# A scan mixer between two expert layers: the last products of a batch added on GpSimd, an earlier join, and half tiles at its start

### What is the reference?

```python
x = x + 0.5 * ffn(layernorm(x)); x = x + mixer(layernorm(x)); x = x + 0.5 * ffn(layernorm(x))

# the mixer: 256 channels, 16 states
xb, z = split(x @ in_proj_w)
xb = silu(causal_conv4(xb, conv_w, conv_b))
proj = xb @ x_proj_w                       # dt rank 8, then b (16), c (16)
dt = softplus(proj[..., :8] @ dt_proj_w + dt_proj_b)
state = exp(dt_t * a) * state + dt_t * b_t * u_t      # over time, for each channel and state
y_t   = sum over s of state[:, s] * c_t[s]
y = (y + D_param * xb) * silu(z);  return y @ out_proj_w
```

### What was edited?

The last four products of a batch (states 12 to 15) are added by GpSimd, so 11 transfers are left per batch. The join now comes ahead of the last addition: it waits for states 13 and 14, and the product of state 15 is added to the joined `u`. In the last batch that addition and the gating are done by VectorE in halves. dt, dt*u and the first inject of a batch are made in halves with a signal each, and the first scan waits for the first half alone. The normalisation multiplies the mean by -1 in an operation on 128x4 elements and then adds it, where it subtracted. The order strings of all five engines are new (left out here).

```diff
         m_inject, m_sum = sem("m_inject"), sem("m_sum")
+        m_first = sem("m_first")
         m_even, m_odd, m_join = sem("m_even"), sem("m_odd"), sem("m_join")
+        m_end = [sem(f"m_end{h}") for h in range(NH)]
...
-        EVENS, ODDS = (S - 2) // 2, (S - 4) // 2
+        SUMS = 4
+        EVENS, ODDS = (S - SUMS) // 2, (S - SUMS) // 2 - 1
...
-            if s_ >= S - 2:
-                return m_sum, 2 * m + s_ - (S - 3)
+            if s_ >= S - SUMS:
+                return m_sum, SUMS * m + s_ - (S - SUMS) + 1
...
                 nc.gpsimd.tensor_scalar(rstd[:, :], mv[:, :, 1], EPS, None, ALU.add).then_inc(power, 1)
+                nc.gpsimd.tensor_scalar(mv[:, :, 0], mv[:, :, 0], -1.0, None, ALU.mult)
                 pool.wait_ge(power, 2 * n + 1)
...
                     ins = nc.gpsimd.tensor_scalar(norm[:, t, :], src[:, t, :], mv[:, t, 0:1], rstd[:, t:t + 1],
-                                                  ALU.subtract, ALU.mult)
+                                                  ALU.add, ALU.mult)
...
-                    if n % S == 0:
-                        pool.wait_ge(m_dtu, m + 1)
                     if n % 2 == 0:
                         pool.wait_ge(ld_b[pair % (NRING // 2)], 16 * (pair // (NRING // 2)) + 16)
+                    if n % S == 0:
+                        for h in range(NH):
+                            pool.wait_ge(m_dtu, NH * m + h + 1)
+                            nc.gpsimd.tensor_tensor(inject[:, n % NINJ, h, :], dtu[:, m % 2, h, :], b_bc[:, n % NRING, :], ALU.mult)\
+                                .then_inc(m_first if h == 0 else m_inject, 1)
+                        continue
...
-                    total = u[:, m % 2, :, :] if s_ % 2 == 0 else y_odd[:, :, :]
+                    total = u[:, m % 2, :, :] if s_ % 2 == 0 or s_ == S - 1 else y_odd[:, :, :]
...
+                    elif s_ == S - 1:
+                        pool.wait_ge(m_join, m + 1)
...
-                    if s_ < S - 2:
+                    if s_ < S - SUMS:
...
                 if st == "join":
-                    pool.wait_ge(m_sum, 2 * n + 2)
+                    pool.wait_ge(m_sum, SUMS * n + SUMS - 1)
+                    pool.wait_ge(*added(S * n + S - 3))
...
                 if st == "gather":
-                    pool.wait_ge(m_join, n + 1)
+                    pool.wait_ge(m_sum, SUMS * n + SUMS)
...
                 if st == "outproj":
-                    pe.wait_ge(m_y, n + 1)
+                    if n < B - 1:
+                        pe.wait_ge(m_y, n + 1)
+                    else:
+                        for h in range(NH):
+                            pe.wait_ge(m_end[h], 2)
...
                 if st == "dt":
-                    dve.wait_ge(m_soft, SOFTS * (n + 1))
-                    nc.vector.scalar_tensor_tensor(out=dt[:, n % 2, :, :], in0=dt_lin[:, :, :], scalar=0.0, in1=dt_abs[:, :, :],
+                    m, h = n // NH, n % NH
+                    dve.wait_ge(m_soft, SOFTS * m + 2 * NH + h + 1)
+                    nc.vector.scalar_tensor_tensor(out=dt[:, m % 2, h, :], in0=dt_lin[:, h, :], scalar=0.0, in1=dt_abs[:, h, :],
                                                    op0=ALU.max, op1=ALU.add).then_inc(m_dt, 1)
                 if st == "dtu":
                     dve.wait_ge(m_dt, n + 1)
-                    dve.wait_ge(m_u, NH * (n + 1))
-                    if n >= 2:
-                        dve.wait_ge(m_inject, S * (n - 1))
-                    nc.vector.tensor_tensor(dtu[:, n % 2, :, :], dt[:, n % 2, :, :], u[:, n % 2, :, :], ALU.mult).then_inc(m_dtu, 1)
+                    m, h = n // NH, n % NH
+                    dve.wait_ge(m_u, n + 1)
+                    if m >= 2:
+                        dve.wait_ge(m_inject, S * (m - 1))
+                    nc.vector.tensor_tensor(dtu[:, m % 2, h, :], dt[:, m % 2, h, :], u[:, m % 2, h, :], ALU.mult).then_inc(m_dtu, 1)
                 if st in ("scan0", "scan1"):
                     h = int(st[-1])
-                    dve.wait_ge(m_inject, n + 1)
+                    if h == 0 and n % S == 0:
+                        dve.wait_ge(m_first, n // S + 1)
+                    else:
+                        dve.wait_ge(m_inject, n + 1)
...
+                if st in ("end0", "end1"):
+                    h, last = int(st[-1]), B * S - 1
+                    total, z = u[:, (B - 1) % 2, h, :], zg[:, (B - 1) % 2, h, :]
+                    dve.wait_ge(m_join, B)
+                    dve.wait_ge(m_read[h], last + 1)
+                    nc.vector.tensor_tensor(total, total, read[:, last % NREAD, h, :], ALU.add).then_inc(m_end[h], 1)
+                    dve.wait_ge(m_end[h], 1)
+                    dve.wait_ge(m_gz, NH * B)
+                    nc.vector.tensor_tensor(z, total, z, ALU.mult).then_inc(m_end[h], 1)
```

More of the change, by code:

```diff
@@ L168, in macaron_kernel @@
             dve=dict(a="w1_low", b="ln", c="xlow", d="route", e="weigh", f="scale", g="epi", h="mixer_weights", i="mln",
-                     j="m_xlo", k="conv", l="dt", m="dtu", n="scan0", o="read0", p="scan1", q="read1", r="mepi"))
+                     j="m_xlo", k="conv", l="dt", m="dtu", n="scan0", o="read0", p="scan1", q="read1", r="mepi", s="end0", t="end1"))
         ORDER = dict(
             sp="""
-                abbbbabbcddebedbeabddeddeebdeebcbddeeddabbdbeeeddeedbabbbcdebdeeddeedddeeecddeeabbdfbeeddbeddeeddeab
@@ L174, in macaron_kernel @@
-                bfebbabbbbff""",
+                abbbbabcbdebdbeaddeebdbddedeecebddbeedadbbbbeeededddecaeedebbddbbeddeeddeecdaeddbbbbeeddedfeeddeabbd
+                efebbabbbbff""",
             pool="""
-                aagggabgccgcdcccaddcdggdcccddbcgccddddcccgddccddfecdcggadccbddcccdgdccdddgccdcdgccddgccddfebcdccgcdc
-                daddcccdgddcccddcgdcgdcdccddcfdecdccgdadccgddccgddcgcddcccgddcdddfegaggggg""",
+                aagggabgacccgdcccdcgddccdgdcbdcccddcggdccddcddcfcddeggcacdcbdcdgcddcccddcdccggdcdcdcgddcfdcedbcgccdd
@@ L178, in macaron_kernel @@
+                cadgcddcdccdcgcgddccdcddcdcfcddccgeddccdacgdcgddcdcgcddcccgddcgddfaggggg""",
             act="""
[L179 to L182, removed]
@@ L183, in macaron_kernel @@
-                sffrdsfffreffsrfsffrffsffsfrffsrffrfsfrffsfsfrffffffffffffbffffdffefffffffffffffffffffffffffff""",
+                aabcffafdffaeaafffbfffffaafffffdfffffffffgfffffefffbffhfffijijfiifkkllffmdnnfofopfpfrfesffqrfsffrfsf
+                frsfffsfrsffrfsrfffsrfffbsfrffsrffhsffrijffrisfjifsfikkllrfmsfdnrsnoopfprfffsrfeffrqsfrffsfsffrrfsff
+                fffrsfbrffsffhsrifjfijfdsfrffsirifffsrfesffrkfkllsmfrnsffrnffsrofoppfsffrqffsfrffsrfffsfrffrfsfshfff
+                rsiffjrfisjrifffsrfibsfrfffsrkkllsrffrfdmffsnfrsnooresrsfppfsfrffsrfffsqffrsffrffrsfffrsffsrfffsfrff
@@ L184, in macaron_kernel @@
+                rsfrfbffsrfdsffrefsfffrsffsfrfsfffrfsrffsfrfffsfrfffffffffbfdffffeffffffffffffffffffffffffffff""",
             pe="""
[L185 to L188, removed]
+                abeeceeedeeeaeeceeeeeeeeeeeeeeffeeeeedeeeeeaffeeeegeehchhheeeeijjeefedeeeeeeeeeeeeeeeaeefeeeeeffeeee
@@ L189, in macaron_kernel @@
+                egeeeheeheheheeciejffjeeedeeeeeeeeeeeekffeeeeaeeecegeeheheeeeheheeedeeefeiejejeeeeeffeeeeeeeefeeeeee
+                kegeehefeehheeeheaeeeecfeeieeejejdffeeeeeeeeeeeeeeeeeeeeefkeeeeeeaeeefceedeeeeeffeeeeeeeeeefeeeeeeee
+                ekeeeeaeffceedeefeeeeeeeeeeefeeeeeeeeeeeeefeeeeeeff""",
             dve="""
-                bacdaebaafffacafadebaffffchgijfkkkkdkkffeblmfnopqfnopnqofpnqopqnopfqnpqfopnqocgfnpoqinpofqnopjqnfpoq
-                kkkkpqknkdopfqnopqpnoelmnoqnfpoqfnpqfopqnornbfpoqnpqgfoipcqnodfpnqjopqnopqfnofpqnokpkqkknokekpfqnfop
@@ L192, in macaron_kernel @@
-                nqonopqfnpoqlfmpnoqnpqogfnpioqnporqffjnpobqnopnqkopfqnpqokkknpfocqfnopnqokpkqdnopnqofpqenopqnpofqnop
-                qnlmgpofqnpoqfpnoqfpnqopnqofrnpoqbnpofqnpocqnpodqefnopnqofpqnopfqnpqgopqfnopnfoqfnopqnpqopnqoffrbffc
-                dfegffffffffg""")
+                bacadaebcafafadaffffaebhffgicjfdkkkkkfkebflmlmnfopqnopnqofpqnpqfopqnopnqofpnqofpnqgoipnqcofpnqojfpno
+                qknpkqfkkkkfodpqnpoqepnolmlmqnonofpqnfopqnpqopfnfoqrbgnpoqfincopqfdpnqjopnfokqkkpnqfopnqoekpqnokkpnq
@@ L197, in steps @@
+                ffopqnopqnopnoqlmlffmpqnopqnopnqogfpnofqinopqrbjfpqnopqkknfopnqokkpnqfokpnqockpfqnodnfopnqofpqenpoqn
+                poqgnpoqlmlpnmqopfqnofpqnopnfoqnfopqnpqopnqfrbopnoqfnopqncopfndqeopqnfopqnpqogfpqnfopqnopqfnofpnoqpf
+                qnostfrbcfdefgffffffffg""")
         def steps(engine):
@@ L337, in _, with normalise @@
             pool.wait_ge(const_set, 2)
-            def normalise(src, mv, rstd, norm, ln, power, norm_free, normed, n):
+            def normalise(src, mv, rstd, norm, ln, power, norm_free, normed, n, frees=1):
                 pool.wait_ge(ln, 2 * n + 2)
                 nc.gpsimd.tensor_scalar(rstd[:, :], mv[:, :, 1], EPS, None, ALU.add).then_inc(power, 1)
```

(13 more changed lines are left out.)

### What did one profiled run look like?

One profiled execution on the slowest core, in us unless ns is written; L12 is line 12 of the kernel. 1 busy time (PEld: TensorE's weight loads), 2 busy tenths in 40 slices (PEclk: granted clock), 3 DMA queues, 4 the chain that ended last, 5 costly groups with the idle time before them and its releaser, 6 DMA issues.

```text
span 522.5 us, 5929 instructions
## 1 busy us (share of the span) xinstructions
PE 484.8 (93%) x1705; PEld 292.8 (56%) x1705; DVE 353.6 (68%) x602; ACT 338.3 (65%) x532; POOL 326.0 (62%) x240
## 2 busy tenths in 40 slices
PE   2999999999998799999899987988998999999997
PEld 1666666456665356656456544445565665666664
DVE  2324134369979888899899899989998989231111
ACT  2554545997767986587997565887856756344442
POOL 3311412069995779995889996587999877740000
PEclk9999999999999999999999999979999999999999
DMA  7840200358898885979797458799878897005000
GB/s 225 241 141 1 82 1 0 109 218 243 162 283 204 229 215 139 256 162 258 200 243 281 119 124 201 164 253 252 252 195 221 210 278 154 1 0 179 4 0 22
DMA packets 33084, 85.22 MB, mean 163 GB/s; under 512 B 4134, under 2 KB 12764, under 8 KB 33052
## 3 DMA queue, kind: packets, MB, share of 16 engines
q1 hardware_dynamic: 25564, 57.58, 33.8%
q0 software_dynamic: 7488, 27.27, 27.7%
HBM read 56.13 MB, written 1.44 MB: 110 GB/s over the span
## 4 chain that ended last, share of the span: by engine, by line
PE 50%; DVE 15%; issue 11%; POOL 10%; ACT 9%; DMA 4%; DVEq 0%; POOLq 0%; ACTq 0%
PE ye_ps L553 23%; PE z_ps L542 20%; DVE d_ps L728 7%; POOL inject L372 3%; DVE read L741 3%; DMA u<-read 3%; POOL f_xT L348 2%; PE yt_ps L567 2%; ACT d_ps L492 2%; ACT hid L431 2%; POOL conv L348 1%; DVE y_part L693 1%; DVE conv L711 1%; DMA y_odd<-read 1%; PE side_ps L606 1%
## 5 line engine op out<-in xcount | busy, mean ns | idle before, releaser
L553 PE MATMUL ye_ps<-hid,w 128*128 128x512 f32 x512 | 264.6, 599 | 4.0 <-DVE y_part L693 4.0
L431 ACT ACTIVATE hid<-z_ps,vec_cols 128x512 f32<-128x512 f32 x256 | 172.5, 682 | 109.0 <-PE z_ps L542 108.0
L542 PE MATMUL z_ps<-f_xhi,w_hi 128*128 128x512 f32 x256 | 180.4, 705 | 6.6 <-ACT hid L431 6.0
L372 POOL TENSOR_TENSOR inject<-dtu,b_bc 128x1024 f32<-128x1024 f32 x64 | 161.1, 2663 | 24.5 <-DVE dtu L723 20.7
L728 DVE TENSOR_TENSOR_SCAN d_ps<-d_ps,inject 128x512 f32<-128x512 f32 x128 | 153.3, 1220 | 14.2 <-ACT d_ps L492 10.0
L492 ACT ACTIVATE d_ps<-xpad,a_neg 128x512 f32<-128x512 f32 x128 | 86.8, 687 | 40.9 <-DVE read L741 38.6
L553 PEld LDWEIGHTS ye_ps<-hid,w 128*128 128x128 f32 x512 | 96.9, 190 | 27.9 <-issue 5.7
L693 DVE SCALAR_TENSOR_TENSOR y_part<-ye_ps,vec_cols,mask_bc 128x512 f32<-128x512 f32 x64 | 47.2, 740 | 88.3 <-PE ye_ps L553 62.7
L542 PE MATMUL z_ps<-f_xhi,w_lo 128*128 128x512 f32 x256 | 102.5, 400 | 0.0
L542 PE MATMUL z_ps<-f_xlo,w_hi 128*128 128x512 f32 x256 | 102.2, 399 | 0.1
L357 POOL TENSOR_TENSOR y_part<-y_part 128x512 f32<-128x512 f32 x30 | 44.3, 1497 | 84.0 <-DVE y_part L693 84.0
(11 more groups left out here) (100 smaller groups left out, 342.9 us busy)
## 6 DMA issues: line engine op xcount, KB each, us to landing
mask_bc<-mask_dram SPq DMA_DIRECT2D x32, 512.0 KB, 6.2
b_bc<-bc_dram SPq DMA_DIRECT2D x32, 512.0 KB, 4.9
c_bc<-bc_dram SPq DMA_DIRECT2D x32, 512.0 KB, 6.5
u<-read POOLq DMA_DIRECT2D x28, 512.0 KB, 6.0
y_odd<-read POOLq DMA_DIRECT2D x24, 512.0 KB, 6.8
w<-in_L_ffn_W_dram SPq DMA_DIRECT2D x4, 512.0 KB, 7.1
b_bc<-in_L_ffn_W_dram SPq DMA_DIRECT2D x6, 256.0 KB, 5.8
xres<-in_L_attn_x_dram SPq DMA_DIRECT2D x4, 256.0 KB, 5.5
```

The source lines that it names most:

```text
L372: nc.gpsimd.tensor_tensor(inject[:, n % NINJ, :, :], dtu[:, m % 2, :, :], bcast, ALU.mult).then_inc(m_inject, 1)
L431: nc.scalar.activation(hid[:, n % NHB, :], z_ps[n % 2][:, :], ACT.Relu, bias=vec_cols[:, i:i + 1]).then_inc(f_relu, 1)
L542: mm = nc.tensor.matmul(z_ps[n % 2][:, :], w[:, i // HT, cols], v[:, g % 2, :], start=(k == 0), stop=(k == 2))
L553: nc.tensor.matmul(ye_ps[e % 2][:, :], w2[:, e % E, ht, :], hid[:, v % NHB, :], start=(ht == 0), stop=(ht == HT - 1)).then_inc(f_down, 1)
```

### How fast was the old version?

| what | value |
|---|---|
| time, median of 3 runs | 526.37 us (523.82 to 526.81) |
| the profiled execution, its own time | 524.74 us |
| its span in the profile | 522.5 us |
| TensorE busy | 484.8 us (93%) |
| VectorE busy | 353.6 us (68%) |
| ScalarE busy | 338.3 us (65%) |
| GpSimd busy | 326.0 us (62%) |
| queue of GpSimd's accumulating transfers | 27.27 MB, 27.7% of 16 engines |

### What happened to the run time?

The edit cost 1.7% of the run time.

| | before | after |
|---|---|---|
| time, median | 526.0 us (4 runs) | 535.02 us (533.14 to 535.5, 4 runs) |
| ratio to before, 95% interval | | 1.0171 [1.0142, 1.0199] |
| the profiled execution, its own time | 524.74 us | 534.95 us |
| its span | 522.5 us | 533.2 us |
| VectorE busy | 353.6 us | 384.2 us |

The kernel is 1.7% slower. VectorE is busy for 30.6 us more, though it was given hardly more work, and GpSimd for less, though it was given more. To see where, both traces are cut at the first scan of each batch. Windows of the kernel before (from:to, length, then busy time and count by engine, granted clock, DMA share, GB/s; PE is TensorE, DVE VectorE, ACT ScalarE, POOL GpSimd): the lead, batches 0 to 3, the rest.

What follows compares the result with a forecast made beforehand. It took VectorE's serial scans and GpSimd, which feeds them, as the bound. Savings of 2.5 (end), 4.5 (batch starts) and 1 us (transfers), less 2 us of GpSimd additions, gave 6 us off 526.4: predicted 520.5 us, range 510 to 530.

Steps and rivals of the forecast that it cites:

- What bounds the kernel: Where the change acts: serial scans on VectorE and GpSimd feeding them, busy 76.57 and 74.41 of 85 us in the last batch.
- the sum: Whole kernel: the savings less the GpSimd additions let through, 6 us off 526.4.
- The rival that was named: GpSimd's 12 us delay the injects in full, only end and first start saved: about 533 us; slower by over 1%, 0.18.
- GpSimd's load: Two more additions for two issues per batch on GpSimd: 3 us more, 12 us in all, 2 us let through.
- The negated mean: In the normalisation: multiplying the mean by -1 and adding it, within 1 us either way.
- The end: After the last product: join moved ahead, four half operations on VectorE, about 2.7 us; 2.5 us saved, not 5.
- The start of a batch: dt, dt*u, first inject in halves: first scan 2.4 us sooner, perhaps a third in three other batches; 4.5 us.
- The transfers' relief: Two fewer accumulating transfers per batch: last addition spared a 1.33 us wait, transfer engines relieved; 1 us saved.

### Why was the prediction wrong?

The main cause: VectorE's operations with both inputs in SBUF stand still while GpSimd runs elementwise operations, and the change made them meet more often. "Held up" is the time by which such operations outlast the undisturbed ones of their shape. It was 34.3 us in the changed kernel and 8.0 us before, and the scans, where VectorE is busy nearly without a gap (329.8 us), took 352.1 us instead of 330.4. In the first three batches VectorE's busy time grew by 24.8 us, 24.1 of it held up, while its idle time fell from 22.6 to 15.2 us: so nothing that VectorE waits for, late injects or TensorE at a lower granted clock (0.97 in the second batch, 1.00 before), made them longer. Nine added waits, by which GpSimd lets the operation of VectorE through first, brought the changed kernel from 535.0 to 515.2 us, with 12.9 us held up and the scans at 333.0 us, although they take away no work.

By the Trainium skill, page SBUF — State Buffer, section Who interferes with whom, "A DVE instruction with two SBUF inputs contends with a GpSimd instruction that reads SBUF" (DVE is VectorE), and one with at most one SBUF input, outside the two-port modes, does not. The trace agrees on both sides: convolution taps of 0.75 us (one tap of the convolution over 128x512 elements) lasted up to 5.99 us, while the scans (1220 ns before, 1219 after) and products (682 ns both) beside the same injects kept their length. The same section of the Trainium skill has whoever issues first hold the shared ports "for the whole instruction", while the other is blocked. The trace differs in two ways, and the measurement decides: the tap of 5.99 us was blocked through two GpSimd instructions in a row (2.69 and 2.68 us), and by the recorded starts it had come first (233.10 us against 233.50).

Point by point:

- What bounds the kernel: the scans on VectorE, with GpSimd close behind. That was right for the scans, and it is why held-up time on VectorE turned into time. TensorE's units do not only fill in beside them, though: with the nine waits TensorE was busy, waits inside its pipeline counted, for 83.1 of the second batch's 84.3 us, and its share of the chain of work that ended last rose from 54% to 66%.
- The step that failed: the sum took VectorE's operations at the lengths of the rows and asked only whether GpSimd would deliver late. It had no term for what GpSimd's operations do to VectorE's own. That term was 26.3 us more held up (34.3 - 8.0); 24.1 us of it lie in the first three batches, which got 17.4 us longer (4.7, 8.1 and 4.6). The trace of the kernel before had it to see: taps with a mean of 1063 ns while most took 744, and one of 5.74 us.
- The rival that was named, GpSimd's 12 us of additions delaying the injects, 533 us: its time came close, its mechanism did not happen. VectorE waited 1.8 us for injects, 4.0 before, and none of the 1.8 in the first three batches, where GpSimd's idle time rose from 41.6 to 62.0 us. With the waits in place, two additions instead of four changed nothing that can be seen (518.0 against 515.2 us). Without them, two took 526.9 instead of 535.0 us, and 13.7 us less was held up: the additions cost by changing what meets. The three hold-ups that vanished in the second batch had lain beside injects.
- GpSimd's load, 12 us more: it fell from 326.0 to 321.3 us. The additions are there, but the last batch's last addition and gating went to VectorE (4.8 us by their lengths before), and the normalisation went from 791 to 458 ns for each 128x128 operation. The negated mean, put at within 1 us either way, took some 16 us off GpSimd (48 operations), for 3.2 us of negations.
- The end, 2.5 us saved: 4.5 us were saved. From the last scan's end to the out-projection it was 9.1 us before (442.5 to 451.6) and 4.6 after (458.4 to 463.0). I had put four GpSimd operations in a row ahead of it; in the changed kernel the join runs beside the last scans, and only four half operations on VectorE come behind their products.
- The start of a batch, 2.4 us in the first: from the first dt to the first scan it went from 4.97 us (107.11 to 112.08) to 4.14, 0.8 us saved, because the second half of dt*u runs into the first half's inject and takes 1.66 instead of 0.69 us. The first scan did come 5.8 us earlier, the rest of it from ahead of dt. In the three other batches, put at a third of 2.4 us each, that stretch did not get shorter (10.3, 12.1 and 11.0 us before, 13.2, 12.3 and 11.9 after). The sum itself was 0.3 us off here: 2.4 us and three thirds of it are 4.8, not 4.5.
- The transfers' relief, 1 us: the transfer engines' busy share fell, from 0.83 to 0.74 in the first batch's scans, but VectorE was not waiting for transfers much (3.7 us before for products, 2.0 after). The wait of 1.33 us that was counted stood ahead of the addition of state 14, not of the last one.

What stays open: the last batch, with nothing held up, took 76.0 us instead of 71.7. VectorE has 2.9 us more to do in it, two scales among it (11 instead of 9), and 1.4 us more idle, 1.8 us of its waiting for injects against 0.6. With two additions instead of four it took 76.1 us as well, and with the old order of steps under all the new operations 70.9: it goes with the order of steps and not with the additions. Which step of the order does it was not followed up. Nor can it be said beforehand where operations will meet: with that old order other ones were held, 30.8 us in all, and the kernel took 551.8 us; of that its end, where the out-projection stands behind other units in TensorE's order, is 12 us longer than the changed kernel's.

### What carries over to other kernels?

Where VectorE is the limit and GpSimd runs beside it, look for VectorE operations whose mean is well above their median, and for what GpSimd ran until they ended; that is a cost that neither engine's wait list shows, since a held operation counts as busy. Count the pairs that can meet (both inputs of VectorE's operation in SBUF) before moving work between transfers and GpSimd's elementwise operations. A short operation on the busier engine can be let through first with one semaphore wait on the other: one such wait, with GpSimd idle for 2.12 us, spared VectorE 5.24 us here (6.76 to 1.52 us for two taps).

### What did the runs show of the hardware that was not expected?

- With the old order under the new operations, a routing operation of 128x32 elements on VectorE took 6.51 us (0.19 us undisturbed): it was held through an addition of two expert results and two injects of GpSimd in a row. How long it took was set by that run of GpSimd operations, not by its own size.
- Of the nine operations of the changed kernel's scans that were held and took 2.5 us or more, seven began within half a microsecond after GpSimd started to issue a transfer, with an elementwise operation next in its queue. The first 0.23 us of an issue did not hold one: in the kernel with the nine waits a routing operation that started 0.04 us into an issue, with an inject starting 0.56 us into it, took its usual 0.19 us (336.60, issue from 336.56). Whether the rest of an issue holds is not shown, but an issue is not needed: with the old order half a dt took 2.87 us instead of 0.69 beside an addition alone.
- On GpSimd the normalisation with subtract and multiply took 791 ns for 128x128 elements, with add and multiply 458 ns.
